# A sparsemax attention loop with its threshold search rebuilt

## What was changed

- The first threshold is no longer a line in the sum but `GUESS[0] * sd + GUESS[1]`, where `sd` is the spread of the scores of a query in a head. The spread comes from the covariance of the keys (`cov`) and the queries: products, a multiplication by the queries, sums per head and square roots, for all queries, ahead of the loop. It is subtracted from the scores with one more product per tile (`tau0`).
- Six passes become four (`PASSES`), all with FP16 relu and mask and a step in one part. The first divides by a count that is estimated from the spread (`slope`).
- After the fourth pass the relu is not summed alone: a product with values that have a column of ones beside each head (`VXh`, `VXl`, 17 columns a head) gives output and sum together, and the mask with the same values gives the change of the output per step. VectorE applies the last step to the output (`corrected`). The output now has queries on the partitions and is turned by TensorE (`turn_out`).
- The products of `keep_warm` are gone, and the work of both streams, and of two neighbouring chunks, stands in a new order on TensorE, VectorE and ScalarE.
- The check of the residual moves to GpSimd.

```diff
-COARSE = 4
-FINE = 2
+PASSES = 4
-LIMIT = 1e-10
-WARM = (5, 4)
-GUESS = (0.0497, -0.1, 0.22)
+LIMIT = 4e-8
+GUESS = (1.5549, -0.086)
+SLOPE = (0.459, 0.011)
...
 # GpSimd, ahead of the loop: ten times
+                nc.gpsimd.tensor_copy(wide(VXh)[:, :, :, 0:HD], v32)
+                nc.gpsimd.memset(wide(VXl)[:, :, :, HD:HW], 0.0)
+                vx(nc.gpsimd.tensor_copy(wide(VXh)[:, :, :, HD:HW], ...))
+                nc.gpsimd.tensor_tensor(wide(VXl)[:, :, :, 0:HD], v32, wide(VXh)[:, :, :, 0:HD], ALU.subtract).then_inc(s_vx, 1)
...
 # VectorE, ahead of the loop
+                for g in range(DH):
+                    nc.vector.tensor_copy(qh[:, g, b * T:(b + 1) * T], qT[:, g, b * T:(b + 1) * T]).then_inc(s_qh, 1)
+            for j in range(4):
+                for g in range(DH):
+                    nc.vector.tensor_tensor(qcq[:, g, j * 512:(j + 1) * 512], S[n // 2 % 2][:, n % 2 * 512:n % 2 * 512 + 512],
+                                            qh[:, g, j * 512:(j + 1) * 512], ALU.mult).then_inc(s_qq, 1)
+                if j > 0:
+                    guess(j - 1)
...
 # VectorE, one chunk
+                for k in range(2, PASSES + 1):
+                    newton(i, 1, k - 1)
+                    mask(i, 0, k, 0)
+                    turned(i, 1, k - 1)
+                    mask(i, 0, k, 1)
+                    newton(i, 0, k)
+                    mask(i, 1, k, 0)
+                    turned(i, 0, k)
+                    mask(i, 1, k, 1)
+                newton(i, 1, PASSES)
+                low(i, 0, 0)
+                turned(i, 1, PASSES)
+                mask(i, 0, PASSES + 1, 0)
+                low(i, 0, 1)
+                mask(i, 0, PASSES + 1, 1)
+                low(i, 1, 0)
+                mask(i, 1, PASSES + 1, 0)
+                corrected(i, 0)
+                low(i, 1, 1)
+                mask(i, 1, PASSES + 1, 1)
+                corrected(i, 1)
...
 # TensorE, one chunk
+                if more:
+                    turn_out(i - 1, 0)
+                scores(i, 0, 0)
+                scores(i, 0, 1)
+                if more:
+                    project(i - 1, 0)
+                    turn_out(i - 1, 1)
+                scores(i, 1, 0)
+                sums(i, 0, 1, 0)
+                sums(i, 0, 1, 1)
+                scores(i, 1, 1)
+                if more:
+                    project(i - 1, 1)
+                turn(i, 0, 1)
+                sums(i, 1, 1, 0)
+                move(i, 0, 1)
+                for k in range(2, PASSES + 1):
+                    sums(i, 1, k - 1, 1)
+                    turn(i, 1, k - 1)
+                    sums(i, 0, k, 0)
+                    move(i, 1, k - 1)
+                    sums(i, 0, k, 1)
+                    turn(i, 0, k)
+                    sums(i, 1, k, 0)
+                    move(i, 0, k)
+                sums(i, 1, PASSES, 1)
+                turn(i, 1, PASSES)
+                move(i, 1, PASSES)
+                outputs(i, 0, 0)
+                outputs(i, 0, 1)
+                outputs(i, 1, 0)
+                outputs(i, 1, 1)
...
-                    for _ in range(n):
-                        mm(X[s][:, 128:512], identb[:], negb[:, 0:512 - 128], start=True, stop=True)
```

More of the change, by code:

```diff
@@ L42 @@
 WS = 64.0
-COARSE = 4
-FINE = 2
+PASSES = 4
 GENERAL = 32
-LIMIT = 1e-10
-WARM = (5, 4)
-GUESS = (0.0497, -0.1, 0.22)
+LIMIT = 4e-8
+GUESS = (1.5549, -0.086)
+SLOPE = (0.459, 0.011)
+FIRST_HEAD = tuple(min(t * P // L, HH - 3) for t in range(KT))
+HW = HD + 1
+OW = H * HW
+SUM_AT, CNT_AT, TURN_AT, OUT_AT = 0, H, 64, 128
 C_ID = 0
@@ L59 @@
 C_ROW = C_BASE + E
-C_ALL = C_ROW + 1
+C_BLK = C_ROW + 1
+C_ALL = C_BLK + P
 def constants():
@@ L128, in flamingo_layer @@
         indh = sb("indh", [P, NT, H], FP16)
+        headh = sb("headh", [P, DH, H], FP16)
         negb = sb("negb", [P, W], BF16)
@@ L203, in flamingo_layer @@
         hT = sb("hT", [P, 2, CAP])
+        early = bufr[:].rearrange("p s c d -> p (s c d)")
+        VXN = B * NT * (3 * HW + 1) // 2
+        VXh = early[:, 0:VXN].bitcast(FP16).rearrange("p (b t c) -> p b t c", b=B, t=NT)
+        VXl = early[:, VXN:2 * VXN].bitcast(FP16).rearrange("p (b t c) -> p b t c", b=B, t=NT)
+        slope = early[:, 2 * VXN:2 * VXN + NCH * H].rearrange("p (c h) -> p c h", c=NCH)
         q_free = qT[:].rearrange("p g n -> p (g n)")
@@ L262, in flamingo_layer @@
         s_kc = sem("s_kc")
+        s_vx = sem("s_vx")
+        s_tz = sem("s_tz")
+        s_qh = sem("s_qh")
+        s_cq = sem("s_cq")
+        s_qq = sem("s_qq")
+        s_varT = sem("s_varT")
+        s_sdT = sem("s_sdT")
+        s_t0 = sem("s_t0")
+        s_offp = sem("s_offp")
         s_vp = sem("s_vp")
@@ L307, in flamingo_layer @@
         s_out = sem("s_out")
[L309 to L354, removed]
@@ L356, in flamingo_layer, with __init__ @@
-        first = Attention("a", COARSE + FINE)
-        general = Attention("g", GENERAL)
+        class General:
+            def __init__(self):
+                self.score = sem("g_score")
+                self.relu = sem("g_relu")
+                self.mask = sem("g_mask")
+                self.sum = sem("g_sum")
+                self.step = sem("g_step")
+                self.stT = sem("g_stT")
+                self.stc = sem("g_stc")
+                self.o = sem("g_o")
+                self.oc = sem("g_oc")
+                self.y = sem("g_y")
+                self.x1 = sem("g_x1")
+                self.link = sem("g_link")
+                self.SC = B * 2 * (GENERAL + 1)
@@ new lines, in flamingo_layer, with __init__ @@
+        class Fast:
+            def __init__(self):
+                self.score = sems("a_score")
+                self.relu = sems("a_relu")
+                self.mask = sems("a_mask")
+                self.low = sems("a_low")
+                self.sum = sems("a_sum")
+                self.step = sems("a_step")
+                self.stT = sems("a_stT")
+                self.stc = sems("a_stc")
+                self.fsum = sems("a_fsum")
+                self.mv = sems("a_mv")
+                self.fix = sems("a_fix")
+                self.oT = sems("a_oT")
+                self.oc = sems("a_oc")
+                self.y = sems("a_y")
+                self.x1 = sems("a_x1")
+                self.delta = sems("a_delta")
+                self.offs = sems("a_offs")
+                self.link = sem("a_link")
+                self.SC = 2 * (PASSES + 1)
+                self.MK = 2 * PASSES
+                self.links = 2 * (PASSES - 1) + 2
@@ L435, in _ @@
                     nc.gpsimd.tensor_tensor(x[:, bass.ds(c, 1), :], x[:, bass.ds(c, 1), :], bob[:].unsqueeze(1), ALU.add).then_inc(s_xb, 1)
+            with gp.Fori(0, CB) as i:
+                for s in range(B):
+                    gp.wait_ge(fast.delta[s], i + 1)
+                    nc.gpsimd.tensor_tensor(rest[:, s, :], delta[:, s, :], delta[:, s, :], ALU.mult).then_inc(fast.offs[s], 1)
+                    gp.wait_ge(fast.offs[s], i + 2)
+                    gp.wait_ge(s_offp, B * i + s + 1)
+                    nc.gpsimd.tensor_tensor(off[:, s, :], off[:, s, :], rest[:, s, :], ALU.add).then_inc(s_offp, 1)
             def weights_high(s, loads):
@@ L472, in _ @@
                 act.sem_inc(s_n2p[s], 1)
-                for q in (first, general):
-                    act.sem_inc(q.relu[s], q.SC)
+                act.sem_inc(fast.relu[s], fast.SC)
             act.sem_inc(s_ge, FT)
@@ L515, in _, with relu, turned_out, chunk @@
                 queries(CB - 1, s)
+            for j in range(4):
+                act.wait_ge(s_varT, j + 1)
+                if j >= 2:
+                    act.wait_ge(s_t0, j - 1)
+                nc.scalar.activation(sdT[:, j % 2, :], X[j % 2][0:H, :], ACT.Sqrt).then_inc(s_sdT, 1)
+            act.wait_ge(s_varT, 5)
+            nc.scalar.activation(slope.rearrange("p c h -> p (c h)"), S[0][:, 1024:1024 + NCH * H], ACT.Sqrt).then_inc(s_sdT, 1)
+            def relu(i, s, k):
+                for n, (a, b) in enumerate(PIECES):
+                    act.wait_ge(fast.score[s], fast.SC * i + 2 * (k - 1) + n + 1)
+                    nc.scalar.activation(rh[:, s, a * P:b * P], S[s][:, a * P:b * P], ACT.Relu).then_inc(fast.relu[s], 1)
+            def turned_out(i, s):
+                act.wait_ge(fast.oT[s], i + 1)
+                nc.scalar.copy(oT[:, s].rearrange("p g t -> p (g t)"), X[s][:, OUT_AT:OUT_AT + D]).then_inc(fast.oc[s], 1)
+            def chunk(i, more):
+                if more:
+                    turned_out(i - 1, 0)
+                relu(i, 0, 1)
+                if more:
+                    turned_out(i - 1, 1)
+                relu(i, 1, 1)
+                for k in range(2, PASSES + 2):
+                    for s in range(B):
+                        relu(i, s, k)
+            chunk(0, False)
+            with act.Fori(1, CB) as i:
+                chunk(i, True)
+            for s in range(B):
+                turned_out(CB - 1, s)
             def attend(q):
```

(257 more changed lines are left out.)

175 lines of the change are left out of this document (96 added, 79 removed).

## What the kernel has to compute

```python
def sparsemax(x):
    x = x - jnp.max(x, axis=-1, keepdims=True)
    zs = -jnp.sort(-x, axis=-1)
    rho = jnp.arange(1, L + 1, dtype=x.dtype)
    cssv = jnp.cumsum(zs, axis=-1) - 1.0
    support = zs > cssv / rho
    k = jnp.maximum(jnp.sum(support, axis=-1, keepdims=True), 1)
    tau = jnp.take_along_axis(cssv, k - 1, axis=-1) / k.astype(x.dtype)
    return jnp.clip(x - tau, 0.0)
...
scores = jnp.einsum('bhqd,bhkd->bhqk', qh, kh) * scale
attn = sparsemax(scores)
out = jnp.einsum('bhqk,bhkd->bhqd', attn, vh)
...
x = x + jnp.tanh(g_xattn[0]) * attention(layernorm(x), ctx)
x = x + jnp.tanh(g_ffn[0]) * experts(layernorm(x))
```

## Baseline

| | |
|---|---|
| time, median of 3 runs | 681.39 us (677.35 to 684.42) |
| profiled execution, span | 681.3 us |
| TensorE busy | 518.7 us (76%) |
| TensorE weight loads busy | 400.0 us (59%) |
| VectorE busy | 414.8 us (61%) |
| ScalarE busy | 255.2 us (37%) |
| GpSimd busy | 140.4 us (21%) |

### Its profile

One profiled execution on the slowest core, in us unless ns is written; L12 is line 12 of the kernel. 1 busy time (PEld: TensorE's weight loads), 2 busy tenths in 40 slices (PEclk: granted clock), 3 DMA queues, 4 the chain that ended last, 5 costly groups with the idle time before them and its releaser, 6 DMA issues.

```text
span 681.3 us, 15401 instructions
## 1 busy us (share of the span) xinstructions
PE 518.7 (76%) x5882; PEld 400.0 (59%) x5882; DVE 414.8 (61%) x1137; ACT 255.2 (37%) x459; POOL 140.4 (21%) x119
## 2 busy tenths in 40 slices
PE   6788888798898988988889885820797879778900
PEld 3577667586675865867758664720465656555700
DVE  3742674756747647567475676760379887897412
ACT  1156435435344354453543532420243434333500
POOL 2051000000000000000000003836035565445054
PEclk9689999999999898998999987555699999998965
DMA  8910000000000000000000000002332455222035
GB/s 248 399 44 1 2 1 0 0 0 0 0 0 0 0 0 0 0 0 0 0 0 0 0 0 2 0 30 95 131 104 104 149 177 177 90 98 82 24 105 164
DMA packets 26186, 37.95 MB, mean 56 GB/s; under 512 B 1763, under 2 KB 22602, under 8 KB 25911
## 3 DMA queue, kind: packets, MB, share of 16 engines
q1 hardware_dynamic: 23792, 32.80, 14.4%
q0 software_dynamic: 1536, 4.20, 1.9%
q10 hardware_dynamic: 839, 0.70, 0.4%
HBM read 27.20 MB, written 10.49 MB: 55 GB/s over the span
## 4 chain that ended last, share of the span: by engine, by line
PE 56%; DVE 23%; issue 12%; DMA 3%; ACT 2%; POOL 2%; DVEq 1%; SPq 0%; POOLq 0%; ACTq 0%
PE S L860 19%; PE X L860 8%; PE S L1098 7%; PE S L1086 6%; PE X L993 5%; DVE qT L823 3%; DVE VB L807 3%; DVE rlo L662 3%; DVE msk L660 3%; DVE partsT L688 2%; PE S L919 2%; DMA x<-x_dram 2%; PE S L1023 2%; POOL qT L464 2%; PE X L976 2%
## 5 line engine op out<-in xcount | busy, mean ns | idle before, releaser
L521 ACT ACTIVATE r<-S 128x512 bf16<-128x512 f32 (+1 forms) x224 | 147.7, 701 | 172.9 <-PE S L860 172.0
L441 POOL TENSOR_TENSOR KB<-w,scale 128x512 f16<-128x512 f32 x32 | 43.6, 1391 | 433.0 <-issue 364.0
L1098 PE MATMUL S<-r,qT 128*128 128x256 f16 x384 | 76.0, 279 | 26.5 <-DVE qT L823 25.8
L555 ACT ACTIVATE qT<-S,b1e 128x384 f16<-128x384 f32 x64 | 37.2, 581 | 131.4 <-PE S L1086 131.4
L823 DVE TENSOR_TENSOR qT<-hT,qT 128x384 f16<-128x384 f32 x64 | 55.1, 861 | 40.9 <-ACT hT L557 40.7
L993 PE MATMUL X<-negb,identb 128*128 128x384 bf16 x360 | 74.7, 336 | 0.0
L1098 PEld LDWEIGHTS S<-r,qT 128*128 128x128 f16 x384 | 38.2, 100 | 44.5 <-DVE qT L823 33.0
L660 DVE TENSOR_SCALAR msk<-r 128x512 bf16<-128x512 bf16 (+1 forms) x160 | 50.7, 317 | 11.9 <-ACT r L521 11.9
L860 PE MATMUL S<-partsT,nega 128*128 128x128 bf16 x640 | 46.5, 219 | 14.9 <-DVE partsT L688 14.9
L860 PE MATMUL X<-indb,r 128*128 128x16 bf16 x1120 | 56.6, 171 | 0.0
L1098 PE MATMUL S<-w2l,qT 128*128 128x256 f16 x192 | 53.6, 279 | 0.0
(11 more groups left out here) (156 smaller groups left out, 901.8 us busy)
## 6 DMA issues: line engine op xcount, KB each, us to landing
w<-w_dram SPq DMA_DIRECT2D x16, 1024.0 KB, 8.7
dispatch_rows<-x SPq DMA_DIRECT2D x2, 1536.0 KB, 15.2
bufr<-dispatch_rows SPq DMA_DIRECT2D x8, 384.0 KB, 6.8
expert_rows<-eo SPq DMA_DIRECT2D x8, 384.0 KB, 3.0
x<-x_dram SPq DMA_DIRECT2D x4, 512.0 KB, 10.8
out_dram<-x SPq DMA_DIRECT2D x4, 512.0 KB, 3.3
b2b<-b_dram SPq DMA_DIRECT2D x8, 128.0 KB, 7.5
cst<-cst_dram SPq DMA_DIRECT2D x1, 288.5 KB, 2.8
```

Of the source, the lines that this page charges most:

```text
L441: nc.gpsimd.tensor_tensor(high[:, s, q], full[:, s, q], scale[:], ALU.mult).then_inc(s_wh, 1)
L521: nc.scalar.activation(out[:, s, a * P:b * P], S[s][:, a * P:b * P], ACT.Relu).then_inc(q.relu[s], 1)
L555: nc.scalar.activation(hh[:, f, :], bank, ACT.Gelu, bias=b1e[:, s, f:f + 1], scale=1 / WS)
L1098: last = mm(S[1][:, 512 * t:512 * t + D], h[:, f, t * P:(t + 1) * P], w2_part(w, s, f), start=f == 0 and n == 0, stop=f == FT - 1 and n == 2)
```

## Measured

Change in run time: -8.9%.

| | before | after |
|---|---|---|
| time, median | 681.24 us (677.35 to 684.42, 4 runs) | 620.46 us (617.79 to 625.31, 4 runs) |
| ratio to before | | 0.9113 (95%: 0.9053 to 0.9173) |
| profiled execution, span | 681.3 us | 620.7 us |
| TensorE busy | 518.7 us | 440.2 us |
| VectorE busy | 414.8 us | 339.5 us |

What follows compares the result with a forecast made beforehand. The prediction took no engine to be full: two streams take turns in a chain. Eight chunks each 12.2 us shorter save 98 us; preparation and draining add 15: 681 - 98 + 15 = 598, so 600 us, 575 to 635.

Steps and rivals of the forecast that it cites:

- the fewer passes: Attention loop: six passes become four and the last two dearer FP16-residual passes go; no time given for this alone.
- Three full passes at 4.3 us, 12.9 us: In each new chunk: three full passes without warm-up products, 4.3 us each, 12.9 us; a coarse pass before took 4.77 us.
- Restart, 9.3 us: In each new chunk: scores 2.4 us a stream, threshold products 0.7 each, projections and transposes, sums; 9.3 us.
- Tail, 7.6 us: End of each new chunk: 7.6 us, set by VectorE with four residual writes, masks and the correction.
- 2 us for waits, 32 us a chunk in all: In each new chunk: 2 us for waits beside restart, passes and tail, 32 us in all.
- 12 us ahead of the loop, 3 us of draining: Outside the loop: query conversion, covariance products, their products with queries, roots and guesses add about 12 us; draining behind, 3.
- The way to the other side: TensorE stays at the lower clock: roughly 22 us of work a chunk become 44, kernel about 700 us; slower 0.04.

## Looking back

### Why the prediction held, and which term was off

The prediction was 600 us, within 575 to 635, with 0.94 for faster. The kernel took 620.46 us, so direction and range held, and of the 81 us forecast as gain 61 came. The new chunk was priced as if TensorE ran at its full clock, and it did not.

**The main cause of the gain** is the pass count, six to four. Cutting the old kernel to four passes, with nothing else changed but the limit of its residual check, took 74.9 us off its time (679.4 to 604.5 us). Putting two passes back into the new kernel added 93.3 us and made it 5% slower than the old one. The prediction put the fewer passes first in its list but did not price them apart from the rest. The old kernel with four passes lacks two passes of refinement in its thresholds; whether the new guess and output step are what makes four passes exact enough was not measured. In time, all the rest of the change nets to between nothing and 15 us: with six passes and no unread products the new kernel took 713.8 and the old one 713.7 us, with four passes and such products in both 589.7 and 604.5 us.

**What was given back** is TensorE's clock. The nine unread products that the old kernel issues in five of its six passes, in front of the transposes, were deleted, and the granted clock of the loop fell from 0.98 to 0.68; in the passes of one chunk it is 0.54, close to the lower of the two levels, 1.2 GHz. Three unread products put back in front of seven transposes a chunk raised the loop's clock to 0.97 and took the kernel to 589.7 us, 31 us below the changed one. The same loss shows in the old kernel: without its unread products it took 713.7 instead of 679.4 us, at a loop clock of 0.66. The Trainium skill, on the page "TensorE: Matmul & The Clock Gate", in its section "What's actually happening", describes the slow state as the default, which activity releases. Its section "A second HAM failure mode: psum-queue depth-cycling" adds that frequent short idle times between groups of products can make the clock go back and forth. The runs agree with both: three unread products in each wait, and nothing else, took the loop's clock from 0.68 to 0.97, and without it the waits for VectorE in the passes were at most 0.9 us, and yet the clock moved between its levels all through the loop.

Point by point, where a chunk is three full passes, then the tail (the last step made on the output, up to its transposes), then the restart (projections, the next scores, the first sums); a half-pass is that of one stream:

- *Three full passes at 4.3 us, 12.9 us.* This is the step that failed. The forecast took a pass to become shorter without the unread products, from 4.77 us. They had stood in time that TensorE spent waiting, so taking them away freed only about 0.3 us, an estimate from a coarse pass of the old kernel without them, mostly at the full clock, that took 4.58 us, and a pass became 5.8 us; the passes took 16.8 us in a middle chunk. At the full clock (unread products put back) they took 13.6 us, so even there the term was 0.7 us short: half a pass is 2.31 us, since the chain waits about 0.7 us for the Newton arithmetic of either stream.
- *Restart, 9.3 us.* It took 12.4 us, and 10.9 us at the full clock, so this term was 1.6 us short whatever the clock. The score and threshold products of stream 0, forecast at 3.1 us, show the clock's part in the chain: 4.53 us in the changed kernel, 2.90 us with the clock held.
- *Tail, 7.6 us.* It took 7.3 us, 6.2 at the full clock. The size held, in part by luck: VectorE sets it, as forecast, only at the full clock; in the changed kernel TensorE's slowed moves and products held the chain for 3.0 us of it.
- *2 us for waits, 32 us a chunk in all.* A middle chunk took 36.5 us, and 35.7 us on average. With the clock held it took 30.6 us, close to the 30 us that the three terms sum to. The sum was that of a kernel at full clock. The 2 us were an allowance too small for the clock.
- *12 us ahead of the loop, 3 us of draining.* The loop starts 10.2 us later. It lost 67.6 us, which is what eight chunks of 35.7 instead of 44.2 us give (68 us), so next to nothing is left for more draining. With 3.2 us less behind the loop, which lie in the spread between executions, this makes the 60.6 us between the spans.
- *The way to the other side*, that at the lower clock TensorE's 22 us of work a chunk become 44 and the kernel takes 700 us, named the right mechanism and mis-sized it. The clock did fall, but not everywhere: over the restart, with its dense FP32 products, it was 0.85. And in a half-pass VectorE's part does not stretch: the half-pass grew from 2.31 to 2.9 us, not to double. The whole loss was 31 us. The forecast named this and left it out of its sum, which put the clock at no cost.

### What to carry to other kernels

A product that nobody reads can hold the clock for the others. Before such filler is deleted from a chain in which TensorE waits for another engine in short pieces, read what the moved and summed products take at either clock: here 0.51 us more for ten of them, and 31 us in the kernel. Filler that fits in the wait itself (three products in the 0.7 us of the Newton arithmetic) cost nothing on the chain in six of seven places, and 0.1 us a chunk in the one where the wait was 0.4 us.

When an iterative loop is rebuilt, measure the iteration count by itself in the old structure. Here that one edit gave 75 us; at equal pass count, and with unread products in both kernels or in neither, all the rest gave between 0 and 15 us. What it cost or saved in exactness is a second question that times do not answer.

### What the runs showed that was not expected

- Waits under 1 us were enough to bring the clock down. In the passes of the changed kernel TensorE was busy 10.33 of 13.90 us, with no wait above 0.9 us, and the granted clock was 0.54. With three more products in each wait it was busy 12.87 of 14.40 us, and the clock was 1.00.
- The tail can keep the clock. With the unread products only in the passes, TensorE was busy 3.55 of 6.10 us in the tail of a middle chunk, and the clock was 1.00 there; what TensorE had done just before seems to matter, which no run tests alone. In the next chunk's tail of the same kernel ten moving products took 1.24 us, so this is not sure from chunk to chunk.
- The price of the lower clock was nearly equal in the two kernels, 34 us with six passes and FP32 outputs and 31 us with four passes and FP16 outputs, but it does not sit in the same place. A coarse pass of the old kernel lost 0.5 us (4.77 to 5.30), a pass of the new one 1.2 us (4.6 to 5.8); the old one lost about half, 16 us, in the stretches of its output products.
